# Scan of a test-time-training layer: engine orders at the slot boundary, and other PSUM banks for the query projection and the second attention's use

## The diff under test

On TensorE projB moves from the start of the slot to between z2b and m2 and writes bank 1; z2 moves ahead of W2T; m2 and b2s write bank 6 and no longer bank 4. On ScalarE the copies of the queries (Qc, Qb0, Qb1) and the quarters of the keys (Kw0 to Kw3) move from the start of the slot to behind Te and Kc, ahead of Gb0 to Gb3, and sq moves ahead of W2Te; Kw is taken from the unit in front. On VectorE the transpose GT moves from the end of a slot to behind x of the next, and w ahead of G1T. Waits of ScalarE and VectorE go through a helper that leaves out those that an earlier wait of the slot covers. The list of copies on the sync engine is not touched.

```diff
-PE_JOBS = ["projB", "gx", "W2T", "z2", "w2", "G1tr", "z1b", "w1", "X2tr", "projA", "m1", "attn", "z2b", "m2", "b2s", "z1"]
+PE_JOBS = ["gx", "z2", "W2T", "w2", "G1tr", "z1b", "w1", "X2tr", "projA", "m1", "attn", "z2b", "projB", "m2", "b2s", "z1"]
...
-         "W2T": (4, 5), "X2tr": (4, 5), "G1tr": (4, 5), "z2b": (4, 5), "m2": (4,), "b2s": (4,), "m1": (5,),
-         "z2": (6, 7), "w1": (6, 7), "attn": (6, 7), "projA": (6,), "projB": (7,)}
...
+         "m2": (6,),
+         "b2s": (6,),
...
+         "projB": (1,)}
...
-          "attn": ("dve", "M2T"), "projA": ("act", "Te"), "projB": ("act", "Qb1")}
...
+         "projA": ("act", "Kc"),
+         "projB": ("act", "Qb1")}
...
-ACT_STEPS = ["Kw0", "Kw1", "Kw2", "Kw3", "Qc", "Qb0", "Qb1", "X2T", "W2Te", "sq", "G1e", "zz", "tanh", "dgh", "X2e", "Kc", "Kb0", "Kb1", "XbT", "Te",
-             "Gb0", "Gb1", "Gb2", "Gb3"]
+ACT_STEPS = ["X2T", "sq", "W2Te", "G1e", "zz", "tanh", "dgh", "X2e", "Kb0", "Kb1", "XbT", "Te", "Kc", "Kw0", "Kw1", "Kw2",
+             "Kw3", "Qc", "Qb0", "Qb1", "Gb0", "Gb1", "Gb2", "Gb3"]
...
-DVE_STEPS = (["x", "G1T", "z0f", "z1f", "w", "W2u", "arg", "var"] + ROOT[0:5] + ["q", ROOT[5], "b1s", ROOT[6], "W1u", ROOT[7], "QT",
...
-             "g1", "o0", "qx", "o1", "g2", "G2", "o2", "b2u", "GT"])
+DVE_STEPS = ["x", "GT", "w", "G1T", "z0f", "z1f", "W2u", "arg", "var", ROOT[0], ROOT[1], ROOT[2], ROOT[3], ROOT[4], "q",
...
+             "u", "b1u", "lrr", "g", "M1T", "KT", "s1", "p", "M2T", "s2", "g1", "o0", "qx", "o1", "g2", "G2", "o2", "b2u"]
...
+        def waits(eng):
+
+            reached = {}
+
+            def need(s, engine, name, back=0):
+                place = len(STEPS[engine]) * (s.c - back) + STEPS[engine].index(name) + 1
+                key = (isinstance(s.i, int), s.c, engine)
+                if s.c >= back and place > reached.get(key, 0):
+                    reached[key] = place
+                    eng.wait_ge(done[engine], at(s, engine, name, back))
+            return need
...
+        after_m2 = bank(BANKS["m2"][0])
...
-                    in_halves(begin(s, "gx", dve=("GT", 1), act=("W2Te", 1), tiles=True), W2T, GT)
+                    in_halves(begin(s, "gx", dve=("GT", 0), act=("W2Te", 1), tiles=True), W2T, GT)
...
-                        act.wait_ge(pe_done, pe_at(s, "w1", 1))
-                        act.wait_ge(act_done, act_at(s, "Kc", 2))
-                        quarter(K_quad[:], K_raw[s.b][:], k)
+                        need(s, "pe", "w1")
+                        need(s, "act", "Kc", 1)
+                        quarter(K_quad[:], K_raw[s.f][:], k)
...
-                    step(V.tensor_tensor(out[s.b][:], bank(4)[:, 0:HD], o_both[:], ALU.add))
+                    step(V.tensor_tensor(out[s.b][:], after_m2[:, 0:HD], o_both[:], ALU.add))
...
-                    dve.wait_ge(act_done, act_at(s, "Gb3"))
+                    need(s, "act", "Gb3", 1)
                     step(V.transpose(GT[:], G2bd[:]))
```

More of the change, by code:

```diff
@@ L360 @@
 NSLOT = NU + 2
-PE_JOBS = ["projB", "gx", "W2T", "z2", "w2", "G1tr", "z1b", "w1", "X2tr", "projA", "m1", "attn", "z2b", "m2", "b2s", "z1"]
-BANKS = {"gx": (0, 1), "z1b": (0, 1, 2, 3), "w2": (2, 3), "z1": (0, 1, 2, 3),
-         "W2T": (4, 5), "X2tr": (4, 5), "G1tr": (4, 5), "z2b": (4, 5), "m2": (4,), "b2s": (4,), "m1": (5,),
-         "z2": (6, 7), "w1": (6, 7), "attn": (6, 7), "projA": (6,), "projB": (7,)}
-READER = {"gx": ("dve", "G1T"), "z1b": ("dve", "xb"), "w2": ("dve", "W2u"), "z1": ("dve", "x"),
-          "W2T": ("act", "W2Te"), "X2tr": ("act", "X2e"), "G1tr": ("act", "G1e"), "z2b": ("dve", "o1"),
-          "m2": ("dve", "b2u"), "b2s": ("dve", "b2u"), "m1": ("dve", "M1T"), "z2": ("dve", "z1f"), "w1": ("dve", "W1u"),
-          "attn": ("dve", "M2T"), "projA": ("act", "Te"), "projB": ("act", "Qb1")}
+PE_JOBS = ["gx", "z2", "W2T", "w2", "G1tr", "z1b", "w1", "X2tr", "projA", "m1", "attn", "z2b", "projB", "m2", "b2s", "z1"]
@@ new lines @@
+BANKS = {"gx": (0, 1),
+         "z1b": (0, 1, 2, 3),
+         "w2": (2, 3),
+         "z1": (0, 1, 2, 3),
+         "W2T": (4, 5),
+         "X2tr": (4, 5),
+         "G1tr": (4, 5),
+         "z2b": (4, 5),
+         "m2": (6,),
+         "b2s": (6,),
+         "m1": (5,),
+         "z2": (6, 7),
+         "w1": (6, 7),
+         "attn": (6, 7),
+         "projA": (6,),
+         "projB": (1,)}
+READER = {"gx": ("dve", "G1T"),
+         "z1b": ("dve", "xb"),
+         "w2": ("dve", "W2u"),
+         "z1": ("dve", "x"),
+         "W2T": ("act", "W2Te"),
+         "X2tr": ("act", "X2e"),
+         "G1tr": ("act", "G1e"),
+         "z2b": ("dve", "o1"),
+         "m2": ("dve", "b2u"),
+         "b2s": ("dve", "b2u"),
+         "m1": ("dve", "M1T"),
+         "z2": ("dve", "z1f"),
+         "w1": ("dve", "W1u"),
+         "attn": ("dve", "M2T"),
+         "projA": ("act", "Kc"),
+         "projB": ("act", "Qb1")}
@@ L369 @@
 READ_IN_NEXT_SLOT = ("z1",)
-ACT_STEPS = ["Kw0", "Kw1", "Kw2", "Kw3", "Qc", "Qb0", "Qb1", "X2T", "W2Te", "sq", "G1e", "zz", "tanh", "dgh", "X2e", "Kc", "Kb0", "Kb1", "XbT", "Te",
-             "Gb0", "Gb1", "Gb2", "Gb3"]
+ACT_STEPS = ["X2T", "sq", "W2Te", "G1e", "zz", "tanh", "dgh", "X2e", "Kb0", "Kb1", "XbT", "Te", "Kc", "Kw0", "Kw1", "Kw2",
+             "Kw3", "Qc", "Qb0", "Qb1", "Gb0", "Gb1", "Gb2", "Gb3"]
 ROOT = rsqrt_steps("r_")
-DVE_STEPS = (["x", "G1T", "z0f", "z1f", "w", "W2u", "arg", "var"] + ROOT[0:5] + ["q", ROOT[5], "b1s", ROOT[6], "W1u", ROOT[7], "QT",
-             ROOT[8], "xb", ROOT[9], "b1l", "dg", ROOT[10], ROOT[11], "xh", "u", "b1u", "lrr", "g", "M1T", "KT", "s1", "p", "M2T", "s2",
-             "g1", "o0", "qx", "o1", "g2", "G2", "o2", "b2u", "GT"])
+DVE_STEPS = ["x", "GT", "w", "G1T", "z0f", "z1f", "W2u", "arg", "var", ROOT[0], ROOT[1], ROOT[2], ROOT[3], ROOT[4], "q",
+             ROOT[5], "b1s", ROOT[6], "W1u", ROOT[7], "QT", ROOT[8], "xb", ROOT[9], "b1l", "dg", ROOT[10], ROOT[11], "xh",
+             "u", "b1u", "lrr", "g", "M1T", "KT", "s1", "p", "M2T", "s2", "g1", "o0", "qx", "o1", "g2", "G2", "o2", "b2u"]
@@ L732, in b2s_ @@
                 def b2s_(s):
-                    o = bank(begin(s, "b2s"))[:, HD:2 * HD]
+                    begin(s, "b2s")
+                    o = after_m2[:, HD:2 * HD]
                     nc.tensor.matmul(o, neg_last[:], G2_kept[:], start=True, stop=True).then_inc(pe_done, 1)
@@ L748, in body @@
                 def body(s):
-                    run(s, s.prep, projB, "projB")
                     run(s, s.back, gx, "gx")
+                    run(s, s.front, z2, "z2")
                     run(s, s.front, W2T_, "W2T")
-                    run(s, s.front, z2, "z2")
                     run(s, s.back, w2, "w2")
@@ L761, in body @@
                     run(s, s.back, z2b, "z2b")
+                    run(s, s.prep, projB, "projB")
                     run(s, s.back, m2, "m2")
@@ L771, in _ @@
             def _(act):
+                need = waits(act)
                 def emit(dst, src, func=ACT.Copy, **kw):
@@ L781, in Qc @@
                 def Qc(s):
-                    act.wait_ge(pe_done, pe_at(s, "projB"))
+                    need(s, "pe", "projB")
                     if s.c >= 2:
                         act.wait_ge(q_stored[s.n], s.at(8, -8 * (s.c % 2)))
-                    emit(Qs[s.n][:], bank(7)[:, 0:W])
+                    emit(Qs[s.n][:], bank(BANKS["projB"][0])[:, 0:W])
                 def Qb(k):
@@ L789, in do @@
                         if s.c >= 2:
-                            act.wait_ge(dve_done, dve_at(s, "QT", 1))
-                        masked(Q_bd[s.n][:], bank(7)[:, 0:W], k)
+                            need(s, "dve", "QT", 1)
+                        need(s, "pe", "projB")
+                        masked(Q_bd[s.n][:], bank(BANKS["projB"][0])[:, 0:W], k)
                     return do
                 def X2T_(s):
-                    act.wait_ge(dve_done, dve_at(s, "x"))
+                    need(s, "dve", "x")
                     if s.c >= 2:
@@ L800, in W2Te @@
                 def W2Te(s):
-                    act.wait_ge(pe_done, pe_at(s, "W2T"))
+                    need(s, "pe", "W2T")
                     emit(W2T[:], wide(4))
@@ L807, in G1e @@
                 def G1e(s):
-                    act.wait_ge(pe_done, pe_at(s, "G1tr"))
+                    need(s, "pe", "G1tr")
                     emit(G1[:], wide(4))
                 def zz(s):
-                    act.wait_ge(dve_done, dve_at(s, "z1f"))
+                    need(s, "dve", "z1f")
                     emit(zs[:], z[:], ACT.Square)
                 def tanh(s):
-                    act.wait_ge(dve_done, dve_at(s, "arg"))
+                    need(s, "dve", "arg")
                     emit(th[:], arg[:], ACT.Tanh, scale=GELU_A * GELU_C)
                 def dgh(s):
-                    act.wait_ge(dve_done, dve_at(s, "q"))
+                    need(s, "dve", "q")
                     emit(bent[:], bend[:], bias=0.5, scale=-0.5 * GELU_D)
                 def X2e(s):
```

(108 more changed lines are left out.)

## The program it belongs to

```python
def step(carry, xs):
    W1s, b1s, W2s, b2s = carry
    XQm, XKm, XVm, etam = xs
    X1 = XKm
    Z1 = X1 @ W1s + b1s
    X2 = gelu_tanh(Z1)
    Z2 = X2 @ W2s + b2s
    gZ2 = ln_l2_bwd(Z2, XVm - XKm, lnw, lnb)
    gZ1 = gZ2 @ jnp.swapaxes(W2s, -1, -2) * gelu_bwd(Z1)
    Attn1 = tril * (XQm @ jnp.swapaxes(X1, -1, -2))
    eta_tril = tril * etam
    b1_bar = b1s - eta_tril @ gZ1
    Z1_bar = XQm @ W1s - etam * Attn1 @ gZ1 + b1_bar
    X2_bar = gelu_tanh(Z1_bar)
    Attn2 = tril * (X2_bar @ jnp.swapaxes(X2, -1, -2))
    b2_bar = b2s - eta_tril @ gZ2
    Z2_bar = X2_bar @ W2s - etam * Attn2 @ gZ2 + b2_bar
    ...
    return ((W1_last, b1_last, W2_last, b2_last), out)
```

## The kernel as it stood

| | before |
|---|---|
| median of three runs | 1599.44 us (1595.65 to 1606.45) |
| profiled execution | 1596.1 us, span 1593.9 us |
| mean granted TensorE clock | 0.838 |
| busy over the span: PE, DVE, ACT | 1288.4, 1032.8, 548.0 us |
| 85 to 1040 us (the scan): PE, DVE, ACT | 723.81, 665.47, 387.50 us; clock 0.79 |

### Its profile

How to read it: one execution, slowest core, us unless ns; L and a number is a source line. 1 busy time by engine, 2 the same in 40 slices (tenths; PEclk the granted TensorE clock), 3 DMA queues, 4 the chain that set the end, 5 groups by cost and what they waited for, 6 DMA issues and landing times. The chain is left out here.

```text
span 1593.9 us, 68630 instructions
## 1 busy us (share of the span) xinstructions
PE 1288.4 (81%) x29360; PEld 969.2 (61%) x29360; DVE 1032.8 (65%) x2860; ACT 548.0 (34%) x1037; POOL 130.8 (8%) x97
## 2 busy tenths in 40 slices
PE   3475778787887878787878776389999999999995
PEld 2233667666666667666767665245766766667663
DVE  3234677776768686868677764642665867766566
ACT  1223444444444444444444441022233222322220
POOL 7300000000000000000000000530210202200000
PEclk8585788887878797879788886557999999999998
DMA  4031222222222222222222212610001001000000
GB/s 101 10 89 32 84 102 76 106 90 90 91 86 91 86 98 79 99 78 111 77 101 77 106 71 88 164 32 10 21 10 40 15 26 40 0 10 10 1 11 20
DMA packets 82713, 101.00 MB, mean 63 GB/s; under 512 B 11288, under 2 KB 61593, under 8 KB 82649
## 3 DMA queue, kind: packets, MB, share of 16 engines
q1 hardware_dynamic: 81082, 97.83, 18.0%
q0 software_dynamic: 1568, 2.36, 0.6%
HBM read 21.23 MB, written 12.88 MB: 21 GB/s over the span
## 5 line engine op out<-in xcount | busy, mean ns | idle before, releaser
L1481 PEld LDWEIGHTS out_bank<-up,Z 128*128 128x128 f32 x1024 | 169.2, 190 | 28.6 <-issue 27.4
L1481 PE MATMUL out_bank<-up,Z 128*128 128x192 f32 x1024 | 176.8, 326 | 1.3 <-DVE acc L1715 1.3
L1555 ACT ACTIVATE Z<-out_bank 128x512 f32<-128x512 f32 x128 | 75.5, 597 | 246.5 <-PE out_bank L1469 246.4
L1468 PE MATMUL out_bank<-H2TA,downA 128*128 128x512 f32 x256 | 133.9, 604 | 0.1
L1469 PE MATMUL out_bank<-H2TB,downB 65*128 65x512 f32 x256 | 132.6, 599 | 0.0
L1715 DVE SCALAR_TENSOR_TENSOR acc<-out_bank,gates,acc 128x192 f32<-128x192 f32 x224 | 80.9, 411 | 69.4 <-PE out_bank L1481 66.0
L728 PE MATMUL scan_psum<-G_kept,M2T 64*64 64x16 f32 x1536 | 65.5, 229 | 63.7 <-DVE o_both L919 61.1
L773 ACT ACTIVATE G2bd<-G2v,own_quarter 128x192 f32<-128x192 f32 x128 | 47.7, 442 | 163.1 <-DVE G2v L1049 163.1
L728 PEld LDWEIGHTS scan_psum<-G_kept,M2T 64*64 64x64 f32 x1536 | 63.1, 168 | 66.3 <-issue 66.3
L681 PE MATMUL scan_psum<-QT,W_old 32*64 32x32 f32 x3072 | 65.2, 228 | 43.0 <-ACT zs L773 29.0
L619 PE MATMUL scan_psum<-WqkvA,hA 128*128 128x384 f32 (+1 forms) x128 | 62.6, 582 | 37.0 <-DVE hB L1179 14.9
(11 more groups left out here) (256 smaller groups left out, 2830.0 us busy)
## 6 DMA issues: line engine op xcount, KB each, us to landing
W_held<-W_new SPq DMA_DIRECT2D x64, 384.0 KB, 3.0
W_old<-W_held SPq DMA_DIRECT2D x64, 384.0 KB, 2.6
X2T_kept<-X2Tr SPq DMA_DIRECT2D x32, 384.0 KB, 2.6
q<-Qs SPq DMA_DIRECT2D x32, 96.0 KB, 1.6
G_kept<-G2v SPq DMA_DIRECT2D x32, 96.0 KB, 1.9
attn<-scan_out SPq DMA_DIRECT2D x32, 96.0 KB, 1.8
O<-attn SPq DMA_DIRECT2D x8, 384.0 KB, 3.5
Qr<-q SPq DMA_DIRECT2D x8, 384.0 KB, 4.1
```

The source lines that it names most:

```text
L1468: nc.tensor.matmul(o, downA[:, w], H2TA[x.par][:], start=True, stop=False)
L1481: q = nc.tensor.matmul(o, Z[:, c % 4, j * P:(j + 1) * P], up[:, c, :], start=(d == 0), stop=(d == 1))
L1555: nc.scalar.activation(Z[:, c % 4, :], z_bank(c)[:, :], ACT.Gelu).then_inc(act_done, 1)
```

## Expected

TensorE was taken to set the pace at the slot boundary. Of 2.2 us won up to gx, part is lost to the clock; 0.9 us stays, 32 times, 29 us, giving 1570 us, range 1525 to 1612.

## Timing with the edit

New time over old: 1.0125, so slower.

The changed kernel takes 1618.97 us (median of four runs, 1618.4 to 1621.07) against 1597.65 us before (median of four runs): a ratio of 1.0125, 95% interval 1.0085 to 1.0165. It is slower. The profiled execution took 1618.84 us, with a span of 1617.0 us.

The account below looks back on a forecast made before the run.

Parts of the forecast that it names:

- the query projection, put into the 2.06 us: TensorE at the slot boundary: projection fills the wait, second attention's product to z1 at full clock, x at 628.5 not 631.0.
- The prediction's sum: Slot boundary up to gx: gx begins near 630.4 instead of 632.6; of 2.2 us, 0.9 us per slot stays.
- the new idle stretch: TensorE between z1 and gx: GT moved behind x makes some 2 us idle, as long as the one that lost the clock.
- the loss behind the idle stretch ahead of gx: TensorE from gx on: part of the 2.2 us expected lost again, 0.9 us per slot staying.
- The pile of copies: Sync queue at slot boundary: copies wait behind Qs, X2Tr and z2 start late, clock low, 1625 us; slower had chance 0.16.
- an idle stretch of 1.30 us: TensorE later in the slot, before the change: this idle stretch does not lower the clock there.

## Afterwards

### Why the prediction was wrong

**The main cause.** The change makes the copies of the queries late in the slot, and the sync engine's list, which it leaves alone, issues the store of the queries first. Behind it stands the copy of X2Tr (the tile that ScalarE writes from x and that z2 reads) to X2T_kept, which the next X2Tr must wait for. In the slot whose x starts at 638.84 us it is the seventh issue and leaves at 640.03 us instead of right behind the attention product, and X2Tr starts at 642.75 us, 2.95 us after x is there. With that one copy issued ahead of the store, and nothing else altered, the kernel takes 1541.04 us: 78 us less than the changed kernel and 0.963 (0.961 to 0.965) of the time before. With all the copies issued early it takes 1539.01 us, so it is this copy alone.

**How the late copy costs its time.** It makes z2 start later, and it adds a second idle stretch of TensorE, 1.25 us ahead of z2, to the 2.32 us ahead of gx. In the slot above the granted clock is 0.5 (1.2 of 2.4 GHz) from gx to G1tr; in 10 of 28 slots it falls again in w1. With three products that nothing reads put into the two idle stretches, and the copy as late as ever (126.2 us of waits for it in both), the kernel took 1557.67 us, 61 us less than the changed kernel. So the clock that the two stretches lose costs about that much, but not all of it is the copy's: with the copy moved, some 2.3 us of idle time ahead of gx stay, and z2 still runs at 0.50. Averages over 28 of the 32 slots of the profiled executions split it (us; for the added products that execution, 1547.58 us, is the fastest of four):

| kernel | granted clock | start of x to start of z2 | start of z2 to next x | slot |
|---|---|---|---|---|
| changed | 0.79 | 4.99 | 21.74 | 26.73 |
| changed, copy of X2Tr moved ahead | 0.88 | 3.41 | 20.47 | 23.88 |
| changed, three products added | 0.99 | 5.04 | 19.42 | 24.46 |

Moving the copy wins 2.85 us per slot: 1.58 us because z2 starts earlier, and 1.27 us in the work behind it. The added products win 2.32 us behind the start of z2 and nothing ahead of it. Of these 2.32 us, 1.05 us are still lost in the kernel with the copy moved (20.47 against 19.42), and go with the idle stretch ahead of gx. So the late copy costs by both, the wait (1.58 us) somewhat more than what follows z2 (1.27 us). That the 1.27 us are all clock is argued from these averages; a kernel with the copy moved and the stretches filled, which would show it, was not run. The Trainium skill's page "TensorE: Matmul & The Clock Gate", section "What's actually happening", says that the slow clock is the default and activity releases it; the trace agrees, 1.00 in gx with the stretches filled and 0.50 without.

**What was right.** The prediction said that the query projection, put into the 2.06 us for which TensorE waited ahead of the second attention's product, would keep the clock full up to z1 and bring x 4.5 us behind the end of z2b instead of 7.0 us. Measured: 4.2 us (634.63 to 638.84), at a clock of 1.00 throughout, with the second attention's product at 1.57 us instead of 2.36 us. This gain is 2.8 us in the slot shown. Over 28 slots the stretch from the start of the attention product to the start of the next x takes 6.41 us on average, against 8.89 us before.

**The step that failed.** The prediction's sum was a gain of 2.2 us per slot up to the start of gx, less what the clock loses again behind the new idle stretch ahead of gx, and 0.9 us were to stay. It has no term for the copies that pile up behind the late store of the queries. That is the step that failed: the late copy of X2Tr cost 2.85 us per slot (26.73 against 23.88 us with it moved), and a slot grew by 0.70 us on average instead of shrinking by 0.9 us. In the slot shown, 3.06 us were lost between the start of x and the end of G1tr: 10.50 us (638.84 to 649.34 us) against 7.44 us before (630.99 to 638.43 us). G1tr before, then after:

```profile
637.55 0.88 PE L630 MATMUL scan_psum<-ident_sb,G1T 128*128 128x128 f32 x6
...
647.84 1.50 PE L668 MATMUL scan_psum<-ident_sb,G1T 128*128 128x128 f32 x6
```

The term that the sum does have, the loss behind the idle stretch ahead of gx, was put too high: with the copy moved, that stretch is still there, and 2.15 us per slot stay (26.03 to 23.88) where 0.9 us were expected. The kernel then takes 29 us less than the 1570 us that were forecast. The pile of copies was named as the strongest way to a slower kernel, by the mechanism that was measured and with 1625 us against 1618.97 us, but slower got a chance of only 0.16. Rows of the kernel before would have given the pile a place in the sum, as an estimate: an issue of the sync queue takes about 0.5 us, six stand ahead of the copy of X2Tr behind Qs, and it takes 2.6 us to land, so X2Tr could not start before some 6 us after Qs. Measured, it was 6.9 us (635.85 to 642.75 us).

**GT behind x.** The prediction charged the new idle stretch to GT's move. With GT alone put back to the end of the slot, ahead of x, the kernel took 1621.26 us, no less, and TensorE stood idle ahead of gx for 74.0 us in all, against 74.9 us. In the changed kernel G2bd, which GT reads, is ready at 638.86 us, and x starts at 638.84 us: ahead of x, GT only makes x wait. The idle stretch comes from x and GT having to stand between z1 and gx in either order, now that z1 ends earlier.

### What to carry to other kernels

When a step is moved, look for every queue that waits for it in a fixed order: here the store of the queries held up a copy that has nothing to do with them, and the price was 78 us. For TensorE, price an idle stretch by the clock of the work behind it, not by its own length alone; a run that fills the stretches with idle products (few instructions, short enough to end in time) shows what the clock costs. It prices all the stretches that it fills together, so to split off the share of one cause the fill is needed both with that cause and without it.

### What the runs showed of the hardware

- The copy of X2Tr was late in being issued, not in moving: from issue to landing it took 2.7 us in the median after, 2.6 us before, with the DMA engines busy to 0.81 to 0.98 in the windows after it was issued.
- The instructions added to the loop have a sharp price: with 25 more products in the slot the instruction queue moved 144 packets instead of 36, TensorE stood up to 6.7 us with nothing to wait for, and the kernel took 1852.97 us; with five wider products it moved 36. That the code of the loop is fetched again is the likely reading; no run isolated it.
- Where the clock falls does not follow from one idle stretch alone. With the copy moved ahead, gx ran at 0.91 right after 2.3 us idle and z2 behind it at 0.50 in the slot shown, one of 8 like it, and in the other 20 of 28 slots the clock was 0.50 already in the idle time. In the changed kernel it was at 0.55 in the 2.2 us of idle time ahead of gx.
- The clock can also fall while TensorE is busy: in the slot shown it is 1.00 from 650.5 to 652 us and 0.50 from 653 us on, all of it busy, behind an idle stretch of 0.99 us ahead of z1b. This happened in 10 of 28 slots of the changed kernel and in 1 of 28 before. The prediction read in one slot before that an idle stretch of 1.30 us does not lower the clock; in that slot it is 1.00 from 638.4 to 643 us, so the reading is right there.
